# Queries normalised and rotated in two halves, an opening in two halves, and the last attention step in another order in a fused two-layer transformer kernel

## The edit

- Opening: x comes in four transfers, one per sequence. VectorE computes statistics, the inverse root (in eleven small operations; before, GpSimd did this with one power) and the normalised tiles for tiles 0 to 3, and then for 4 to 7, ahead of its wait for the tables. TensorE turns four tiles and forms their logits, then the other four. It begins with twelve matmuls on zeros.
- Queries: squares and rotation of the next tile come in two halves of eight heads, the first ahead of the scores' parts, the second behind parts 0 and 2; the root comes behind part 3.
- Last attention step: tile 7's probabilities are turned in pairs through two banks, and its values go to two banks. The projection of tile 7 stands in one piece behind it, and layer 1's first transposes and value matmuls behind that.

```diff
...
-FIRST_STEP, LAST_STEP = -1, NT + 2
+FIRST_STEP, LAST_STEP = -1, NT + 1
...
+        def turned_bank(t, s):
+            return 0 if t == NT - 1 and s % 2 else 4
+        def out_bank(t, s):
+            return 2 if t == NT - 1 and s % 2 else 6
         def turn_probs(pe, t, s):
             u = t * NSUB + s
             pe.wait_ge(pn, 2 * t + s // 2 + 1)
             pe.wait_ge(cn, t + 1)
-            wait(pe, pt_sb, u)
+            wait(pe, pt_sb, u - (t == NT - 1))
             for hg in range(NG):
-                ins = nc.tensor.transpose(ps[4][0:NKEY, hg * P:(hg + 1) * P], PB[:, t % 2, s * NG + hg, :], IDN[:, :])
+                ins = nc.tensor.transpose(ps[turned_bank(t, s)][0:NKEY, hg * P:(hg + 1) * P], PB[:, t % 2, s * NG + hg, :], IDN[:, :])
             ins.then_inc(pt_ps, 1)
...
         def values(pe, t, s):
...
             if s > 0:
-                wait(pe, ao_sb, u)
+                wait(pe, ao_sb, u - (t == NT - 1))
             elif t + 3 < NT:
                 pe.wait_ge(q_ev, (t + 3) * NG + 3)
             elif t + 1 < NT:
                 pe.wait_ge(t_sb, (t + 2) * NG)
             else:
                 pe.wait_ge(ao_sb, u)
-            nc.tensor.matmul(ps[6][:, :], VW[b % 2][0:NKEY, i * D:(i + 1) * D], PTB[s % 2][0:NKEY, :], start=True, stop=True).then_inc(pv_ps, 1)
+            nc.tensor.matmul(ps[out_bank(t, s)][:, :], VW[b % 2][0:NKEY, i * D:(i + 1) * D], PTB[s % 2][0:NKEY, :], start=True, stop=True).then_inc(pv_ps, 1)
         def project(pe, t, k):
...
+        def last_values_pe(pe):
+            t = NT - 1
+            for k in range(NG - 1):
+                project(pe, t - 1, k)
+            turn_probs(pe, t, 0)
+            turn_probs(pe, t, 1)
+            project(pe, t - 1, NG - 1)
+            values(pe, t, 0)
+            values(pe, t, 1)
+            turn_probs(pe, t, 2)
+            turn_probs(pe, t, 3)
+            values(pe, t, 2)
+            values(pe, t, 3)
+        def last_values_act(act):
+            t = NT - 1
+            blocks_exp(act, t)
+            probs_T(act, t, 0)
+            probs_T(act, t, 1)
+            outs(act, t, 0)
+            outs(act, t, 1)
+            probs_T(act, t, 2)
+            probs_T(act, t, 3)
+            outs(act, t, 2)
+            outs(act, t, 3)
         def attention_pe(pe, g):
...
             if s == 0:
                 wait(act, opg, t)
-            nc.scalar.activation(ao4[:, :, s, :], v3(ps[6][:, :], H), ACT.Copy).then_inc(ao_sb, 1)
...
                 for i in beats(g, NG + s):
                     expert_act(act, i)
-        def query_rms(dve, st, t):
-            x = RR[:, t % TPB * H:(t % TPB + 1) * H]
-            y, a = RTMP[:, 0:H], RTMP[:, H:]
-            st.wait()
-            nc.vector.tensor_scalar(x, SSQ[:, t % TPB * H:(t % TPB + 1) * H], 1.0 / D, RMS_EPS, ALU.mult, ALU.add).then_inc(qss, 1)
-            dve.wait_ge(qss, t + 1)
+        def inverse_root(st, x, n):
+            y, a = RTMP[:, 0:n], RTMP[:, H:H + n]
             st.link(nc.vector.tensor_scalar(y.bitcast(I32), x.bitcast(I32), -0.5, float(0x5f3759df), ALU.mult, ALU.add))
             for i in range(3):
                 st.link(nc.vector.tensor_tensor(a, y, y, ALU.mult))
                 st.link(nc.vector.scalar_tensor_tensor(out=a, in0=a, scalar=-0.5, in1=x, op0=ALU.mult, op1=ALU.mult))
                 if i < 2:
                     st.link(nc.vector.scalar_tensor_tensor(out=y, in0=a, scalar=1.5, in1=y, op0=ALU.add, op1=ALU.mult))
-            nc.vector.scalar_tensor_tensor(out=x, in0=a, scalar=1.5, in1=y, op0=ALU.add, op1=ALU.mult).then_inc(qpow, 1)
-        def query_squares(dve, st, t):
-            dve.wait_ge(q_ev, t * NG + NG)
+            return nc.vector.scalar_tensor_tensor(out=x, in0=a, scalar=1.5, in1=y, op0=ALU.add, op1=ALU.mult)
+        def opening_norm(dve, st, hf):
+            mv = v3(MV[:, :], NT)
+            tiles = range(hf * NT // 2, (hf + 1) * NT // 2)
+            for t in tiles:
+                if t % TPB == 0:
+                    dve.wait_ge(ld_x[t // TPB], 16)
+                st(nc.vector.bn_stats(STAT[:, 6 * t:6 * t + 6], x3[:, t, :]))
+            st.wait()
+            for t in tiles:
+                st(nc.vector.bn_aggr(mv[:, t, :], STAT[:, 6 * t:6 * t + 6]))
+            st.wait()
+            r = RSTD[:, tiles[0]:tiles[-1] + 1]
+            st.link(nc.vector.tensor_scalar(r.unsqueeze(2), mv[:, tiles[0]:tiles[-1] + 1, 1:2], LN_EPS, None, ALU.add))
+            st.link(inverse_root(st, r, len(tiles)))
+            for t in tiles:
+                nc.vector.tensor_scalar(xn3[:, t, :], x3[:, t, :], mv[:, t, 0:1], RSTD[:, t:t + 1],
+                                        ALU.subtract, ALU.mult).then_inc(xn_ok, 1)
+        def query_rms(dve, st, t):
+            x = RR[:, t % TPB * H:(t % TPB + 1) * H]
+            st.wait()
+            nc.vector.tensor_scalar(x, SSQ[:, t % TPB * H:(t % TPB + 1) * H], 1.0 / D, RMS_EPS, ALU.mult, ALU.add).then_inc(qss, 1)
+            dve.wait_ge(qss, t + 1)
+            inverse_root(st, x, H).then_inc(qpow, 1)
+        def query_squares(dve, st, t, j):
+            dve.wait_ge(q_ev, t * NG + 2 * j + 2)
             wait(dve, qn, t)
-            st(nc.vector.reduce_sum(SSQ[:, t % 2 * H:(t % 2 + 1) * H], v3(SQ, H), AX))
-            query_rms(dve, st, t)
-        def query_rotate(dve, t):
-            q3 = v3(QB[t % TPB], H)
-            x1, x2 = q3[:, :, 0:HR], q3[:, :, HR:ROPE]
-            c, s = (bc(w[:, t % TPB, :].unsqueeze(1), [P, H, HR]) for w in (cos0, sin0))
-            tmp = [v3(ROT[:, i * H * HR:(i + 1) * H * HR], H) for i in range(2)]
-            wait(dve, q_rot, t * 2)
+            n = SSQ[:, t % 2 * H:(t % 2 + 1) * H]
+            st(nc.vector.reduce_sum(n.rearrange("p (i j h) -> p j i h", i=2, j=2)[:, j], SQ.rearrange("p (i j h d) -> p j i h d", i=2, j=2, h=4)[:, j], AX))
+        def query_rotate(dve, t, j):
+            q4 = QB[t % TPB].rearrange("p (i j h d) -> p j i h d", i=2, j=2, h=4)[:, j]
+            x1, x2 = q4[:, :, :, 0:HR], q4[:, :, :, HR:ROPE]
+            c, s = (bc(w[:, t % TPB, :].unsqueeze(1).unsqueeze(2), [P, 2, 4, HR]) for w in (cos0, sin0))
+            tmp = [ROT[:, i * H * HR // 2:(i + 1) * H * HR // 2].rearrange("p (i h d) -> p i h d", i=2, h=4) for i in range(2)]
+            n = 2 * t + j
+            dve.wait_ge(q_ev, t * NG + 2 * j + 2)
+            wait(dve, q_rot, n * 2)
             nc.vector.tensor_tensor(tmp[0], x1, s, ALU.mult).then_inc(q_mul, 1)
             nc.vector.tensor_tensor(tmp[1], x2, s, ALU.mult).then_inc(q_mul, 1)
-            dve.wait_ge(q_mul, t * 4 + 1)
+            dve.wait_ge(q_mul, n * 4 + 1)
             nc.vector.tensor_tensor(x1, x1, c, ALU.mult).then_inc(q_mul, 1)
-            dve.wait_ge(q_mul, t * 4 + 2)
+            dve.wait_ge(q_mul, n * 4 + 2)
             nc.vector.tensor_tensor(x2, x2, c, ALU.mult).then_inc(q_mul, 1)
-            dve.wait_ge(q_mul, t * 4 + 3)
+            dve.wait_ge(q_mul, n * 4 + 3)
             nc.vector.tensor_tensor(x1, x1, tmp[1], ALU.subtract).then_inc(q_rot, 1)
-            dve.wait_ge(q_mul, t * 4 + 4)
+            dve.wait_ge(q_mul, n * 4 + 4)
             nc.vector.tensor_tensor(x2, x2, tmp[0], ALU.add).then_inc(q_rot, 1)
         def query_norm(dve, t):
             dve.wait_ge(qpow, t + 1)
-            dve.wait_ge(q_rot, t * 2 + 2)
+            dve.wait_ge(q_rot, t * 4 + 4)
             q3 = v3(QB[t % 2], H)
             nc.vector.tensor_tensor(q3, q3, bc(RR[:, t % 2 * H:(t % 2 + 1) * H].unsqueeze(2), [P, H, D]), ALU.mult).then_inc(qn, 1)
             for k in range(NG):
                 for i in beats(g, k):
                     gate_dve(dve, i + 2)
+                if k == NG - 1 and on(g + 1):
+                    query_squares(dve, st, g + 1, 0)
+                    query_rotate(dve, g + 1, 0)
             for s in range(NSUB):
                 if on(g - 1):
                     window_probs(dve, st, g - 1, s)
                 if s == 0 and on(g + 1):
-                    query_squares(dve, st, g + 1)
+                    query_squares(dve, st, g + 1, 1)
                 if s == 1:
                     if on(g - 3):
                         take_out(dve, g - 3)
                     if on(g - 1):
                         window_norm(dve, st, g - 1, 0)
-                    if on(g + 1):
-                        query_rotate(dve, g + 1)
+                if s == 2 and on(g + 1):
+                    query_rotate(dve, g + 1, 1)
+                if s == 3 and on(g + 1):
+                    query_rms(dve, st, g + 1)
                 for i in beats(g, NG + s):
...
-        ld_x, ld_c, ld_rt, ld_sh, ld_aw, ld_cp, ld_wg, ld_ct = (
-            sem(n) for n in ("ld_x", "ld_const", "ld_router", "ld_shared", "ld_attn_w", "ld_comp", "ld_wg", "ld_attn_tables"))
...
+        N_WARM = 12
...
         def layer1_pe(pe):
             for k in range(NG):
                 project(pe, NT - 1, k)
-                if k == 1:
-                    for t in TILES1[0]:
```

(77 more changed lines are left out.)

## What the kernel has to compute

```python
x = L0_attn_h
xn = _layernorm(x, axis=-1)
x = x + _L0_attn_ref(xn, ...) + _L0_ffn_ref(xn, ...)
xn = _layernorm(x, axis=-1)
x = x + _L1_attn_ref(xn, ...) + _L1_ffn_ref(xn, ...)

# _L0_attn_ref
q = (h @ Wq_c @ Wq_up).reshape(b, t, H, D).transpose(0, 2, 1, 3)
q = rmsnorm(apply_partial_rope(q, cos, sin), q_norm_w)
k_sw = rmsnorm(apply_partial_rope(h @ Wk, cos, sin), k_norm_w)
v_sw = h @ Wv
ck = rmsnorm(h.reshape(b, nb, M * HID) @ W_comp, k_norm_w)
c_out = attend(c_scores, valid[None, None], sink, ck, 'bhtn,bnd->bhtd')
sw_out = attend(sw_scores, sw_mask[None, None], sink, v_sw, 'bhts,bsd->bhtd')
ao = (c_out + sw_out).transpose(0, 2, 1, 3).reshape(b, t, G, H // G * D)
inter = jnp.einsum('btgf,gfi->btgi', ao, Wg)
return inter.reshape(b, t, G * INTER) @ Wo

# _L0_ffn_ref
logits = flat @ router_w + router_b
topk_p, topk_i = jax.lax.top_k(jax.nn.softmax(logits, axis=-1), TOP_K)
# every chosen expert: relu(x @ w1 + b1) @ w2 + b2, weighted by its gate; two shared experts are averaged
```

## The kernel as it stood

| | before |
|---|---|
| median of the runs | 576.98 us (574.68 to 578.88) |
| the profiled execution, its own time | 580.07 us |
| its span in the profile | 578.3 us |
| TensorE matmul busy | 516.3 us (89%) |
| VectorE busy | 347.9 us (60%) |
| ScalarE busy | 313.8 us (54%) |
| GpSimd busy | 305.6 us (53%) |
| chain that ended last | PE 45%, DVE 21%, issue 13%, ACT 9%, DMA 6%, POOL 5% |

### One profiled run, no edit

One profiled execution on the slowest core, in us unless ns is written; L12 is line 12 of the kernel. 1 busy time (PEld: TensorE's weight loads), 2 busy tenths in 40 slices (PEclk: granted clock), 3 DMA queues, 4 the chain that ended last, 5 costly groups with the idle time before them and its releaser, 6 DMA issues.

```text
span 578.3 us, 9728 instructions
## 1 busy us (share of the span) xinstructions
PE 516.3 (89%) x2951; PEld 393.8 (68%) x2951; DVE 347.9 (60%) x964; ACT 313.8 (54%) x739; POOL 305.6 (53%) x227
## 2 busy tenths in 40 slices
PE   0998999998889999999999999999979988899971
PEld 0655778877767877887878778888757354465550
DVE  3279843564828538439267186161664988998643
ACT  0225226767478577676576585675632249566530
POOL 3000434887577747667667567663311044888860
PEclk9999999999899999999999999999999999999996
DMA  8950615998698968657767668685289012656676
GB/s 282 356 199 6 169 51 117 211 233 212 136 322 209 245 149 176 163 112 177 161 144 167 149 151 180 144 176 96 32 246 287 9 46 62 95 92 99 89 85 218
DMA packets 87282, 90.40 MB, mean 156 GB/s; under 512 B 26688, under 2 KB 75264, under 8 KB 86848
## 3 DMA queue, kind: packets, MB, share of 16 engines
q1 hardware_dynamic: 66608, 61.50, 37.5%
q0 software_dynamic: 19584, 27.24, 27.8%
q10 hardware_dynamic: 1040, 1.05, 0.5%
HBM read 65.32 MB, written 22.60 MB: 152 GB/s over the span
## 4 chain that ended last, share of the span: by engine, by line
PE 45%; DVE 21%; issue 13%; ACT 9%; DMA 6%; POOL 5%; SPq 0%; another core or an unknown queue 0%; POOLq 0%; ACTq 0%; DVEq 0%
PE bank L557 8%; PE bank L904 7%; DMA expert_sums<-expert_weights,token_of_slot 4%; PE bank L913 3%; PE bank L912 3%; POOL tiles L1106 3%; ACT normed L605 3%; PE bank L549 3%; PE bank L521 3%; POOL expert_sums L1113 2%; PE bank L1809 2%; DVE sum_squares L694 2%; PE bank L566 2%; PE bank L894 2%; PE bank L509 2%
## 5 line engine op out<-in xcount | busy, mean ns | idle before, releaser
L874 POOL DMA_INDIRECT expert_sums<-expert_weights,token_of_slot x79 | 126.7, 1603 | 60.4 <-ACT expert_weights L936 43.3
L866 POOL DMA_INDIRECT expert_weights<-normed_x,token_of_slot x79 | 96.8, 1225 | 114.4 <-DVE token_of_slot L370 47.2
L904 PE MATMUL bank<-expert_weights 128*88 128x128 f32 x632 | 83.4, 274 | 0.5 <-issue 0.4
L904 PEld LDWEIGHTS bank<-expert_weights 128*88 128x88 f32 x632 | 73.6, 158 | 1.9 <-issue 1.7
L557 PE MATMUL bank<-out_weights,expert_weights 128*128 128x256 f32 x256 | 60.1, 380 | 1.4 <-ACT expert_weights L642 1.4
L1113 POOL DMA_INDIRECT expert_sums<-expert_weights,token_of_slot x23 | 46.9, 2038 | 13.7 <-issue 5.5
L557 PEld LDWEIGHTS bank<-out_weights,expert_weights 128*128 128x128 f32 x256 | 46.4, 190 | 8.2 <-ACT expert_weights L642 3.1
L727 DVE SCALAR_TENSOR_TENSOR expert_weights<-bank,blocks_valid 128x64 f32<-128x64 f32 x32 | 7.1, 222 | 68.2 <-ACT expert_weights L619 66.1
L913 PE MATMUL bank<-expert_weights 89*128 89x256 f32 x158 | 47.1, 379 | 0.0
L912 PE MATMUL bank<-expert_weights 88*128 88x256 f32 x158 | 47.1, 379 | 0.0
L936 ACT ACTIVATE expert_weights<-bank,chosen_bf 128x256 f32<-128x256 f32 x79 | 37.6, 476 | 16.1 <-PE bank L913 10.9
(11 more groups left out here) (276 smaller groups left out, 1066.6 us busy)
## 6 DMA issues: line engine op xcount, KB each, us to landing
expert_weights<-experts_out SPq DMA_DIRECT2D x79, 192.8 KB
expert_weights<-experts_in SPq DMA_DIRECT2D x79, 176.0 KB
expert_weights<-L_ffn_wi SPq DMA_DIRECT2D x32, 128.0 KB
expert_weights<-w_comp SPq DMA_DIRECT2D x1, 2048.0 KB, 9.4
expert_weights<-fold_g SPq DMA_DIRECT2D x1, 2048.0 KB, 13.8
expert_sums<-zeros SPq DMA_DIRECT2D x2, 1024.0 KB, 18.7
expert_weights<-L_ffn_wo SPq DMA_DIRECT2D x16, 128.0 KB
normed<-expert_sums SPq DMA_DIRECT2D x2, 1024.0 KB, 6.8
```

The source lines that it names most:

```text
L866: nc.gpsimd.indirect_dma_start(xt0[g % 4], None, xn0, bass.IndirectOffsetOnAxis(ap=MAP[:, g:g + 1], axis=0)).then_inc(gathered[g % 4], 16)
L874: nc.gpsimd.indirect_dma_start(sums0[g % 2], bass.IndirectOffsetOnAxis(ap=MAP[:, g:g + 1], axis=0), yt0[g % 4], None, compute_op=ALU.add). ...
L904: ins = nc.tensor.matmul(ps[5][0:DHB, c * P:(c + 1) * P], w[:, k * DH + c * DHB:k * DH + (c + 1) * DHB], xT0[g % NXT][:, k * P:(k + 1) * P ...
```

## Forecast, written ahead of the run

The prediction took TensorE as nearly full in most of the kernel, with chains of dependent work at the start and last attention step. Opening, steps and end: 576.98 - 8.5 - 6.5 - 1.5 = 560.5 us, range 554.5 to 568.5.

## Timing with the edit

Change in run time: -2.7%.

The changed kernel takes 560.72 us (558.26 to 563.09) against 575.83 us for the kernel before on the same chip: ratio 0.9731, 95% interval 0.967 to 0.9793, so 2.7% faster. The recorded execution has a span of 558.9 us against 578.3 us, 19.4 us less. That is more than the 15.1 us between the medians: the recorded execution of the kernel before itself took 580.07 us, 4.2 us above its median, so what the two traces show stretch by stretch is in part that one execution's own.

The account below looks back on a forecast made before the run.

Parts of the forecast that it names:

- steps' term: Steady attention steps: scores wait 7.3 us in six waits for VectorE; splitting the query work gains 6.5 us.
- cause named for the waits: Steady steps: squares, root (2.3 us each) and rotation (3.6 us) of the next queries stand between the block reads.
- opening's term: Kernel start: last logit at 16.5 to 19.6 us instead of 26.14; 6.5 to 10 us stay, counted as 8.5.
- end's term: Last attention step: last values at 444.6 instead of 445.83 us; gain 1.2 plus 0.3 for what follows.
- strongest rival: Root behind last block read: eight steps each wait 2.3 us more, start gives half; about 585 us, slower 0.02.

## Review

### Why the total was right while three of its terms were off

The forecast was 576.98 - 8.5 - 6.5 - 1.5 = 560.5 us (opening, steps, end), and the measured time 560.72 us, 2.7% under the kernel before. Put back one at a time in the changed kernel, the three parts cost 5.2, 11.1 and -0.1 us in their stretches of the traces, 16.2 us together against the 16.5 that were forecast: two terms too large and one too small cancelled, and that is luck. Against the kernel before the two traces show 6.6, 11.9 and 0.0 us, and 1.0 us behind them where nothing was changed; but its recorded execution took 580.07 us against a median of 575.83.

**The main cause is the query part.** The scores of each tile of 128 tokens come in four parts, 0 to 3, through one PSUM bank, and VectorE must read a part before TensorE writes the next. Between these reads VectorE also squares the next tile's queries, takes the inverse root for their norm, and rotates them, and TensorE stood waiting for such a read. Put back alone in the changed kernel, this part cost 11.1 us between the first up-projection and the last scores (324.34 against 313.27 us), and the kernel took 571.97 us. TensorE's waits for those reads were 8.8 us with it put back and are 0.8 us with the change.

**The steps' term was too small: 6.5 us forecast, 11.9 measured (11.1 by putting the part back).** The forecast took the 7.3 us of waits that the view put down to VectorE. It left out this line of the kernel before, the same wait with no releaser named, which makes the 7.3 us 8.8:

```profile
PE bank L521 <- issue: 1.5, 1, 1.5
```

With the part put back the view names VectorE for a wait of 1.53 us at this same place. And the forecast priced only the waits: TensorE was empty for 8.0 us more with the part put back, and its same matmul records were busy for 3.1 us more. Behind the longest wait, 2.0 us in tile 0, the granted clock went down; in the stretch behind it the same 115 matmul records took 17.53 us before and 15.83 after, 1.7 us, with the same empty time. The forecast's size, 6.5 us, is what tiles 1 to 7 gave by themselves (241.0 to 234.5); tile 0 gave 4.5 us (2.8 in its scores, 1.7 in the clock behind them), and 0.9 us ahead of its scores came back in no experiment and are not assigned.

**The cause named for the waits was half right.** The forecast blamed squares, root and rotation together and the length of the pieces. With only the 2.3 us root taken out of the way, the kernel still took 570.24 us: VectorE then stood idle 1.6 us ahead of the read of part 1, which waits for TensorE and ScalarE itself, so the root had sat mostly in slack. With only the rotation moved, unsplit, from behind part 1 to behind part 2, the steps took 314.17 us, 0.9 us more than with the whole change. So the 3.6 us of rotation between the reads of parts 1 and 2 made the waits, all but one: squares and root, between the reads of parts 0 and 1, made a wait of 1.5 us in tile 0, and one of 1.7 us is still there when only the rotation is moved. Splitting the pieces and moving the root are worth some 0.9 us at most, near what such traces differ by (312.20 to 313.79 us in four with the split queries). The forecast added up the work and did not ask, read by read, whether VectorE or its input came last.

**The opening's term was too large: 8.5 us forecast, 6.6 measured (5.2 by putting the old opening back).** The order of events came as forecast, with the last router logit at 19.06 us, inside the stated 16.5 to 19.6; but VectorE was sooner than forecast (the second half's normalised tiles at 13.4 to 14.4 us, and not 15.3) and TensorE slower. What was lost is the clock: the first half's logits came at a granted clock of 1.00 (16 records in 1.87 us), TensorE stood empty from 12.0 to 13.47 us, and the granted clock fell at about 12.6 us to 0.50 until past 22 us. So the second half's logits took 3.46 us, and the 16 shared matmuls, for which the forecast counted on some 6.9 us, took 8.85, more than the 8.36 of before. With four idle matmuls put into that gap the clock stayed at 1.00, the steps began 3.4 us earlier, 10.0 us before those of the kernel before, and the kernel took 557.3 us. The Trainium skill, in "TensorE: Matmul & The Clock Gate", section "What's actually happening", says that the throttled state is the default and activity releases it. The traces agree: behind the idle matmuls at the start a router record took 117 ns and not the 219 ns of before, and the matmuls added in the gap kept it so. The idle matmuls are not the only way there, as with the old opening put back, without them, the 32 router records took 139 ns on average. With the same old opening the steps began at 87.63 us in one kernel and at 86.21 in another, as TensorE was slow and fast at other moments, so 1.4 of the 6.6 us is chance.

**The end's term missed: 1.5 us forecast, 0.0 measured.** TensorE was empty for 3.0 us of the 16.1 in which the last values alternate with ScalarE's copies (13.08 us busy), where the forecast read some 5. Pipelining them through two banks let the last projection start 1.7 us and end 3.2 us earlier; the forecast had it end 4 us earlier. It missed that the projection needs tile 6's projection to have been added to the residual, and that VectorE does this behind an 8.1 us load of expert sums, their addition and the statistics of tiles 0 to 3: a new wait of 1.5 us. Then the seven transposes and value matmuls that used to stand among the projection's pieces stood bare behind it: 8.9 us from the projection's end to the last values, 5.6 us in the old order. So 3.2 us were won and 3.3 given back, where the forecast had 4 and 2.8. With the old end put back alone the kernel took 560.09 us, and the stretch from the last scores to layer 1's routing 33.55 against 33.61 us.

**The slower outcome did not come.** The forecast's strongest rival was that the root, moved behind the last part, would hold up the release of the queries in each step. The root delayed no consumer: of TensorE's waits in the steps none rose by more than 0.2 us (2.7 us ahead of the queries' up-projection and 1.2 us ahead of turning the probabilities, both as before).

**What stays open.** Of the 19.4 us between the two traces 3.3 came back in no experiment: 1.4 in the opening, 0.9 ahead of the first scores, and 1.0 between layer 1's routing and the end, a stretch that varies from 130.3 to 132.4 us over the eight traces. Whether adding tile 6's residual earlier would make the new end pay was not tried.

### What to carry to other kernels

Where an engine frees a buffer several times in a row, write down for each read when its input is ready and when its consumer needs it, and look first at the work ahead of a read whose input is early and whose consumer waits; moving other work fills or empties slack. In this kernel moving one 3.6 us block by one slot gave back 10.2 of the 11.1 us of the whole rearrangement of the queries, and moving a 2.3 us one 3.2. When a reorder shortens a chain, follow what the moved pieces used to hide behind and which old cheap wait now comes last; and remember that slow matmuls may follow a TensorE wait, which its length alone does not price.

### What the runs showed of the hardware

Short empty times of TensorE were followed by half clock in some places and not in others. In the opening of the changed kernel it had run idle matmuls from 1.11 us and turned tiles and run the first half's router matmuls from 8.66 us on, then stood empty from 12.0 us, and in this row the granted clock is already at 0.50, the lower of its two levels:

```profile
12.60:13.20 0.60, 0.00 (x0) 0.00 (x0) 0.52 (x3) 0.00 (x0) 0.00 (x0) 0.50 1.02 360
```

At the last projection a wait of 1.77 us, in the kernel in which only the rotation was moved, was followed by 0.58 on average for 3.3 us and 1.7 us more for the same 32 matmul records. It was not the length of the wait that decided: at the same place one of 1.5 us, with the change, passed at 1.00, and so did this one of 1.78 us, in the kernel with the gap in the opening filled:

```profile
408.85 7.14 PE L564 MATMUL bank<-out_weights,expert_weights 128*128 128x256 f32 x32 [1.78 <-DVE residual L827]
```

In tile 0's scores it is the same: behind a wait of 1.60 us, in the kernel in which only the root was moved, the granted clock fell to 0.50, and behind one of 1.75 us, with only the rotation moved, it stayed at 1.00. What sets the two apart the runs do not show. In the changed kernel with the old opening put back the clock fell at about 22 us, while TensorE was busy with router matmuls and then shared ones; its last empty time, 0.56 us, had ended at 19.08 us:

```profile
22.00:26.00 4.00, 4.00 (x12) 2.25 (x12) 2.37 (x23) 0.00 (x0) 0.00 (x0) 0.50 0.97 410
```

The granted clock in the records can also be silent about a slow start: before the change the router's 32 records took 7.01 us (219 ns each) at a recorded 1.00. With the change 16 of them took 1.87 us (117 ns each) behind the idle matmuls, and the 16 of the second half 3.25 us in the chain (203 ns each) at a recorded 0.50, so the 219 ns look like those of the lower level. In these traces the duration of a known matmul was the surer sign of the clock, and the recorded clock the second.
